# Two-layer attention and mixture-of-experts kernel: weight remainders on VectorE behind the slot table, scale and shift of the second attention at the evacuation of its transposes

## What was changed

All 24 remainders of the first layer's weights are computed by VectorE behind the slot table. In the second attention gamma and beta are held as columns (two values per partition); the normalised queries and keys are transposed as they are, two transposes each, and both are scaled and shifted where the transposes leave their banks: the queries by VectorE in four operations, with gamma and beta times a 0/1 column `half` that parts odd and even heads, the keys by ScalarE in two. The queries' transposes move up in TensorE's order, and the statistics of queries and keys move back in VectorE's.

```diff
-            def qk_affine(t):
-                pool.wait_ge(qk_norm, 2 * (t + 1))
-                pool.tensor_tensor(qkn[:, 0, :], qkn[:, 0, :], vec["q_gamma"][:], ALU.mult).then_inc(qk_scaled, 1)
-                pool.tensor_tensor(qkn[:, 1, :], qkn[:, 1, :], vec["k_gamma"][:], ALU.mult).then_inc(qk_scaled, 1)
-                wait(pool, qt_done, t)
-                pool.wait_ge(qk_scaled, 2 * t + 1)
-                for r in range(PAR):
-                    pool.tensor_tensor(q_odd_even[:, r], as_parity(qkn[:, 0, :])[:, r],
-                                       as_parity(vec["q_beta"][:])[:, r], ALU.add).then_inc(qk_ready, 1)
-                pool.wait_ge(qk_scaled, 2 * t + 2)
-                pool.tensor_tensor(qkn[:, 1, :], qkn[:, 1, :], vec["k_beta"][:], ALU.add).then_inc(qk_ready, 1)
...
+            def q_affine(t):
+
+                dve.wait_ge(qt_done, t + 1)
+                wait(dve, s_done, t)
+                for r in range(PAR):
+                    for c in range(KC):
+                        last = dve.tensor_scalar(qT[:, r * KC + c, :], PT[1][:, c * P:(c + 1) * P],
+                                                 q_cols[:, 0, r, c:c + 1], q_cols[:, 1, r, c:c + 1], ALU.mult, ALU.add)
+                last.then_inc(qt_ready, 1)
...
             def prepare_second():
                 dve.wait_ge(vec_loaded, nvec)
+                dve.tensor_reduce(half[:], ident[:].rearrange("p (m r w) -> p r m w", r=PAR, w=DH), AX.XY, ALU.add)
...
+                dve.drain()
+                for a, name in enumerate(("q_gamma", "q_beta")):
+                    for r in range(PAR):
+                        dve.tensor_scalar(q_cols[:, a, r, :], cols[name][:], half[:, r:r + 1], None, ALU.mult)
...
                     subtract(i, p, 3)
+                if on(i + 1):
+                    q_affine(i + 1)
                 if on(i - 2):
                     new_stats(i - 2, p)
                     dve.drain()
                     new_aggregate(i - 2, p)
-                if on(i + 2):
-                    qk_stats(i + 2)
                 if on(i - 1):
                     sums(i - 1)
-                if on(i + 2):
-                    dve.drain()
-                    qk_aggregate(i + 2)
                 if on(i + 4):
                     x_stats(i + 4, p)
...
                 if on(i + 4):
                     dve.drain()
                     x_aggregate(i + 4, p)
+                if on(i + 2):
+                    qk_stats(i + 2)
+                    dve.drain()
+                    qk_aggregate(i + 2)
...
-                act.copy(flat(kT), PT[0][:, D:2 * D]).then_inc(kt_ready, 1)
-
-            def qt(t):
-                act.wait_ge(qt_done, t + 1)
-                wait(act, s_done, t)
-                act.copy(flat(qT), PT[1][:]).then_inc(qt_ready, 1)
+                for c in range(KC):
+                    last = act.activation(kT[:, c, :], PT[0][:, D + c * P:D + (c + 1) * P], ACT.Identity,
+                                          bias=cols["k_beta"][:, c:c + 1], scale=cols["k_gamma"][:, c:c + 1])
+                last.then_inc(kt_ready, 1)
...
             def k_transpose(t):
-                pe.wait_ge(qk_ready, 3 * (t + 1))
+                pe.wait_ge(qk_norm, 2 * (t + 1))
...
-                for x in range(PAR * KC):
-                    last = pe.transpose(PT[1][:, x * P:(x + 1) * P], qpad[:, x * P:(x + 1) * P], ident[:])
+                for c in range(KC):
+                    last = pe.transpose(PT[1][:, c * P:(c + 1) * P], qkn[:, 0, c * P:(c + 1) * P], ident[:])
                 last.then_inc(qt_done, 1)
...
                     k_transpose(i + 1)
+                    q_transpose(i + 1)
                 if on(i + 3):
                     xn_transpose(i + 3, q)
...
-                if on(i + 1):
-                    q_transpose(i + 1)
                 if on(i):
                     weights_transpose(i, p, 0)
...
-                for k in range(16):
-                    high, low, raw = core.pieces(False)(k)
-                    pool.wait_ge(core.high_ready[0], k + 1)
-                    rest(pool, low, raw, high)
-                for k in range(2):
-                    high, low, raw = core.pieces(True)(k)
-                    pool.wait_ge(down_high, k + 1)
-                    rest(pool, low, raw, high)
...
             link(dve.tensor_copy(st["place"][:], found_id[:]))
-            for k in range(2, 8):
+            for k in range(16):
+                high, low, raw = core.pieces(False)(k)
+                dve.wait_ge(core.high_ready[0], k + 1)
+                rest(dve, low, raw, high)
+            for k in range(8):
                 high, low, raw = core.pieces(True)(k)
                 dve.wait_ge(down_high, k + 1)
                 rest(dve, low, raw, high)
```

More of the change, by code:

```diff
@@ L22 @@
 NJ = P // GRP
-QROW = D + DH
 VROW = 2 * DH
@@ L200, in attention @@
         rsum, osb, oT = sb("rsum", [P, H]), sb("osb", [P, D]), sb("oT", [P, KC, P])
-        xst, xmv, xrs = sb("xst", [P, 6]), sb("xmv", [P, 2, 2]), sb("xrs", [P, 2, 2])
+        xst, xmv, xrs = sb("xst", [P, 2, 6]), sb("xmv", [P, 2, 2]), sb("xrs", [P, 2, 2])
         nst, nmv, nvar, nrs = sb("nst", [P, 6]), sb("nmv", [P, 2, 2]), sb("nvar", [P, 2, 2]), sb("nrs", [P, 2, 2])
@@ L211, in attention @@
         else:
-            cols = {r: sb(r, [P, KC]) for r in ("ln_scale", "ln_bias")}
+            cols = {r: sb(r, [P, KC]) for r in ("ln_scale", "ln_bias", "q_gamma", "q_beta", "k_gamma", "k_beta")}
+            half, q_cols = sb("half", [P, PAR]), sb("q_cols", [P, 2, PAR, KC])
             spread, rw_raw, w_mean = sb("spread", [P, KC, P]), sb("rw_raw", [P, KC, E]), sb("w_mean", [P, 2, KC])
-            vec = {r: sb(r, [P, D]) for r in ("q_gamma", "q_beta", "k_gamma", "k_beta")}
-            qpad, qkn = sb("qpad", [P, PAR * QROW]), sb("qkn", [P, 2, D])
+            qkn = sb("qkn", [P, 2, D])
             qkst, qkmv, qkrs = sb("qkst", [P, 2, 6]), sb("qkmv", [P, 2, 2]), sb("qkrs", [P, 2, 2])
@@ L219, in attention @@
             xz = sb("xz", [P, 2, D])
-            q_odd_even = qpad[:].rearrange("p (r w) -> p r w", r=PAR)[:, :, 0:D].rearrange(
-                "p r (m w) -> p r m w", w=PAR * DH)[:, :, :, 0:DH]
         S = [core.bank[j] for j in range(NJ)]
@@ L233, in upto @@
             return n * (min(t, nt) if isinstance(t, int) else t)
-        def as_parity(ap):
-            return ap.rearrange("p (m r w) -> p r m w", r=PAR, w=DH)
         x_loaded = core.x_loaded
@@ L257, in attention @@
             xz_loaded = [sem("xz_loaded0"), sem("xz_loaded1")]
-            qk_mv, qk_var, qk_rstd, qk_norm, qk_scaled, qk_ready, floored = (
-                sem(s) for s in ("qk_mv", "qk_var", "qk_rstd", "qk_norm", "qk_scaled", "qk_ready", "floored"))
+            qk_mv, qk_var, qk_norm, floored = (sem(s) for s in ("qk_mv", "qk_var", "qk_norm", "floored"))
             qt_done, kt_done = sem("qt_done"), sem("kt_done")
@@ L303, in weights_and_vectors @@
                 else:
[L304 to L307, removed]
+                    for r, dst in cols.items():
+                        vector(dst, io[f"L1_{'ffn' if r.startswith('ln') else 'xattn'}_{r}"])
                     vector(rw_raw, moe.router.rearrange("(c p) e -> p c e", p=P))
@@ L345, in _ @@
             if not first:
-                pool.memset(qpad[:], 0.0).then_inc(init, 1)
                 pool.memset(floor[:], EPS).then_inc(init, 1)
@@ L440, in _ @@
             if not first:
-                pool.wait_ge(init, 5)
+                pool.wait_ge(init, 4)
                 pool.wait_ge(vec_loaded, nvec)
@@ L464, in body_second @@
                     qk_std(i + 1, 1 - p)
-                if on(i + 1):
-                    qk_affine(i + 1)
                 if on(i + 3):
@@ L486, in x_stats @@
                 dve.wait_ge(x_loaded[0], 16)
-                dve.bn_stats(xst[:], X[:, t, :] if first else xz[:, p, :])
+                dve.bn_stats(xst[:, p, :], X[:, t, :] if first else xz[:, p, :])
             def x_aggregate(t, p):
-                dve.bn_aggr(xmv[:, p, :], xst[:]).then_inc(x_mv, 1)
+                dve.bn_aggr(xmv[:, p, :], xst[:, p, :]).then_inc(x_mv, 1)
             def q_evacuate(t):
@@ L704, in qk_normalise @@
                 wait(act, kt_done, t)
-                wait(act, qk_ready, 3 * t)
+                wait(act, qt_done, t)
                 for a in range(2):
@@ L805, in body_second @@
                     kt(i + 1)
-                    qt(i + 1)
                 if on(i):
@@ L1770, in laid_out @@
         a = a.reshape(H, DH)[HEADS].reshape(KC, P).T
-    elif name in ("L0_xattn_bq", "L0_xattn_bk", "L1_ffn_ln_scale", "L1_ffn_ln_bias"):
+    elif name in ("L0_xattn_bq", "L0_xattn_bk", "L1_ffn_ln_scale", "L1_ffn_ln_bias",
+                  "L1_xattn_q_gamma", "L1_xattn_q_beta", "L1_xattn_k_gamma", "L1_xattn_k_beta"):
         a = a.reshape(KC, P).T
```

## What the kernel has to compute

```python
# first experts: E = 4, F = 1024, two experts per token
h = silu(einsum('td,edf->etf', xf, w1)) * einsum('td,edf->etf', xf, w3)
out = einsum('te,etd->td', gates, einsum('etf,efd->etd', h, w2))
# second attention: 16 heads of 16
qp = _layernorm(q @ Wq, q_gamma, q_beta)
kp = _layernorm(k @ Wk, k_gamma, k_beta)
vp = v @ Wv
attn = softmax(einsum('bqhd,bkhd->bhqk', qh, kh) * scale)
x = einsum('bhqk,bkhd->bqhd', attn, vh).reshape(B, S, D)
return x @ Wo + bo
```

## Baseline

| | us |
|---|---|
| measured, median of 3 runs | 2129.19 (2128.51 to 2130.2) |
| the profiled execution's own time | 2130.4 |
| its span | 2128.7 |
| TensorE busy | 1871.6 (88%) |
| VectorE busy | 1158.0 (54%) |
| ScalarE busy | 840.2 (39%) |
| GpSimd busy | 892.2 (42%) |
| mean granted TensorE clock | 0.943 |

### One profiled run, no edit

How to read it: one execution, slowest core, us unless ns; L and a number is a source line. 1 busy time by engine, 2 the same in 40 slices (tenths; PEclk the granted TensorE clock), 3 DMA queues, 4 the chain that set the end, 5 groups by cost and what they waited for, 6 DMA issues and landing times. The chain is left out here.

```text
span 2128.7 us, 49449 instructions
## 1 busy us (share of the span) xinstructions
PE 1871.6 (88%) x14620; PEld 1583.7 (74%) x14621; DVE 1158.0 (54%) x2712; ACT 840.2 (39%) x1757; POOL 892.2 (42%) x1471
## 2 busy tenths in 40 slices
PE   5999994379999999999985999999739988999997
PEld 4888883258888888888874677777538766888886
DVE  4787876963343333333333666666466664444443
ACT  2766665402222222222222666666532242222222
POOL 4877775502332323333223555555233322333333
PEclk9999997559999999999997999999869998999999
DMA  6511110201111111111114711111012213333332
GB/s 207 189 42 38 43 40 24 79 8 28 30 25 29 27 27 30 25 30 27 27 20 137 245 63 50 59 52 57 24 56 74 76 63 45 54 54 54 54 51 42
DMA packets 116454, 122.61 MB, mean 58 GB/s; under 512 B 21056, under 2 KB 105536, under 8 KB 116384
## 3 DMA queue, kind: packets, MB, share of 16 engines
q1 hardware_dynamic: 90224, 86.37, 12.9%
q0 software_dynamic: 26160, 35.34, 9.8%
HBM read 64.65 MB, written 48.63 MB: 53 GB/s over the span
## 5 line engine op out<-in xcount | busy, mean ns | idle before, releaser
L57 DVE TENSOR_TENSOR f0r_hT_low<-bank,f0r_hT_high 128x512 fp32r<-128x512 f32 x134 | 92.6, 691 | 335.7 <-ACT f0r_hT_high L1530 335.7
L1520 ACT ACTIVATE f0r_sg<-bank 128x512 f32<-128x512 f32 x134 | 80.0, 597 | 473.8 <-PE bank L1447 473.8
L1447 PE MATMUL bank<-high,f0r_xT_high 128*128 x536 | 180.7, 418 | 8.2 <-issue 7.5
L733 ACT COPY a_weightsT<-bank 128x512 f32<-128x512 f32 x256 | 147.5, 589 | 74.0 <-PE bank L900 71.0
L1447 PE MATMUL bank<-low,f0r_xT_high 128*128 x536 | 167.9, 395 | 0.0
L1447 PE MATMUL bank<-high,f0r_xT_low 128*128 x536 | 167.3, 393 | 0.0
L728 ACT ACTIVATE a_scores<-a_scores 128x512 f32<-128x512 f32 x256 | 161.4, 642 | 11.4 <-POOL a_scores L394 10.4
L900 PE MATMUL bank<-ident,a_scores 128*128 128x128 f32 x1024 | 155.5, 280 | 2.9 <-issue 2.5
L1673 POOL TENSOR_TENSOR f0r_turn_taken<-eps 128x1 f32<-128x1 f32 x67 | 12.8, 192 | 336.3 <-DVE f0r_index L1603 336.3
L394 POOL TENSOR_TENSOR a_scores<-a_scores,a_mx 128x512 f32<-128x512 f32 x128 | 131.7, 1039 | 46.7 <-DVE a_mx L529 46.7
L1520 ACT ACTIVATE f1r_sg<-bank 128x512 f32<-128x512 f32 x71 | 42.5, 598 | 251.7 <-PE bank L1447 251.7
(11 more groups left out here) (279 smaller groups left out, 4891.6 us busy)
## 6 DMA issues: line engine op xcount, KB each, us to landing
f1r_xin<-slots_in SPq DMA_DIRECT2D x71, 128.0 KB, 2.0
slots_in<-a_zeros SPq DMA_DIRECT2D x32, 258.0 KB, 2.6
a_ctxT<-ctx SPq DMA_DIRECT2D x64, 128.0 KB, 2.1
raw<-L_ffn_w SPq DMA_DIRECT2D x2, 4096.0 KB, 16.3
X<-a_xw SPq DMA_DIRECT2D x64, 128.0 KB, 2.0
sums<-a_xw SPq DMA_DIRECT2D x32, 128.0 KB, 1.9
raw_down<-L_ffn_w SPq DMA_DIRECT2D x1, 4096.0 KB, 18.9
rows<-r_rows SPq DMA_DIRECT2D x32, 128.0 KB, 1.7
```

Of the source, the lines that this page charges most:

```text
L57: return dve.tensor_tensor(out, whole, high.bitcast(F32), ALU.subtract)
L733: act.copy(PTs[:, j % 2, :], PT[j % 2][:]).then_inc(pt_copied, 1)
L1447: last = pe.matmul(out, lhs(a, c), w(b, c), start=start and number == 0 and c == 0, stop=stop and number == 2 and c == chunks - 1)
L1520: act.activation(sg[:, r, :], Gb[r][:], ACT.Silu).then_inc(silu_done, 1)
```

## On the chip

| | before | after |
|---|---|---|
| median of four executions, us | 2129.05 | 2095.53 |
| lowest to highest, us | 2128.51 to 2130.2 | 2094.59 to 2102.69 |
| span of the profiled execution, us | 2128.7 | 2101.0 |
| VectorE / GpSimd busy, us | 1158.0 / 892.2 | 1187.5 / 757.0 |
| first router: VectorE's first operation to the first expert's gather index, us | 105.97 | 91.77 |

A forecast was written before the change was run, and what follows sets the result against it. VectorE's serial chain was taken to bound the first router, TensorE the second attention. From 2129.2 us, 14.6 (router), 19 (tiles) and 3 (pipeline fill) were taken off: 2092.6 us; predicted 2092 us, range 2080 to 2106.

The forecast's parts named there:

- The router, forecast 14.6 us less: First router, bound by VectorE's serial chain: about 35 us removed, 20.7 us of remainders added, net 14.6 us less.
- 35 us of VectorE's chain: First router: 18 stretched VectorE operations take together 39.7 us, unstretched an estimated 4.4 us, so about 35 us go.
- 18 remainders moved behind the table: First router, VectorE's tail: 18 added remainders at 1.15 us each, 20.7 us.
- TensorE bounds the second attention: Second attention: TensorE is the bound, busy some 92% of it, at full clock.
- 0.6 us a tile, 19 us in all: Second attention, 32 tiles: fewer transposes and no wait for evacuated queries save 0.6 us per tile, 19 us in all.
- the two transposes saved: Second attention: each tile loses two of four query transposes, 0.60 us for four, so 0.3 us less.
- the wait ahead of the scores: Second attention, between transposes and scores: the wait for evacuated queries, 0.24 us idle, up to 0.47, should vanish.
- 3 us at the pipeline's fill: Second attention: filling the pipeline without GpSimd's affine chain, and smaller vector loads, may give 3 us.
- The rival, VectorE's queue as the bound: Second attention: VectorE's in-order queue bounds the loop, 1.12 us per tile adds 36 us, 2141 us; slower given 0.02.
- 2.38 us in which VectorE idled once a tile: Second attention: VectorE idles 2.38 us ahead of the statistics, where the added copies were expected to fit.
- the four scaled copies: Second attention: VectorE takes four scaled copies per tile, about 1.1 us by estimate.

## Looking back

### Why the prediction was nearly right, and where its steps missed

The changed kernel took 2095.53 us where 2092 was forecast, in a range of 2080 to 2106; before it took 2129.05. The main cause is in two parts, shown one at a time. With the remainders moved alone the kernel took 15.7 us less (2115.68 against 2131.37), with the second attention changed alone 19.9 us less (2111.52 against 2131.37). In the first, the gain comes from VectorE's chain, 34.8 us shorter without GpSimd's remainders beside it, against 20.4 us of added work behind it; in the second, from a tile that takes 11.25 us in place of 11.87. That the total came within 4 us of the forecast is in part luck: the medians differ by 33.5 us, but in the two traces the touched phases gave 14.2 and 16.1 us, 30.3 in all, where 36.6 were forecast for them.

**The router, forecast 14.6 us less: right, 14.2 in the trace.** The forecast said that small VectorE operations take about as long as one remainder of GpSimd while GpSimd works, that 35 us of VectorE's chain are lost so, and that 18 remainders moved behind the table cost 20.7 us. The chain from the first stretched operation to the slot table fell from 50.60 to 15.84 us, 34.8 less, and the remainders behind the table grew from 6.9 to 27.3 us, 20.4 more. That it is GpSimd, and not something else beside the chain, was shown by holding GpSimd's remainders back behind the table: the chain took 15.84 us, as in the changed kernel, and the stretching appeared where GpSimd now worked. The kernel then took 1.0023 of the time before, 4.4 us more. So the gain needs both: the chain freed, and the work on VectorE, which does a remainder in 27.42 / 24 = 1.14 us where GpSimd takes 2.34. The Trainium skill, page "SBUF — State Buffer", section "Who interferes with whom", says that a VectorE instruction with two SBUF inputs, or a copy in a two-port mode, and a GpSimd instruction that reads SBUF shut each other out for a whole instruction, and that a reduction never takes part. The trace agrees: a subtraction with two inputs in SBUF took 2.13 us, and 0.29 without GpSimd beside it, the reductions 0.29 both times. The Trainium skill, page "GPSIMD Engine Reference", section "3.1 Elementwise — side-by-side cycle accounting", measures GpSimd 1.96 times slower on a two-input addition of 2048 elements; here it is 2.34 / 1.14 = 2.05 times at 1024.

**TensorE bounds the second attention: right as a mechanism.** With a second pair of transposes put into the changed loop a tile took 0.18 us more for 0.22 us of TensorE work. TensorE is not busy all the time, though: in the changed kernel it still waits 0.7 us a tile for copies that ScalarE makes (15.2 us in 21 tiles).

**0.6 us a tile, 19 us in all: the rate was right, one of its terms and the total were not.** The rate was 0.62 us (11.87 to 11.25). The forecast took 0.3 us for the two transposes saved, half of a row that says 0.60 for four, and about as much for the wait ahead of the scores. The starts of neighbouring groups lie 0.22 us apart for a pair, since the end of one overlaps the next: that term was mis-sized. The wait ahead of the scores gave 0.31 us (0.84 to 0.53 from the transposes before them), and some 0.1 us came from smaller places that no run names. The rate came out so close because they made up for the transposes' too large price, and that is luck. Over the phase the total fell short. From the first scores to the last the traces have 361.9 us before and 347.0 after, 14.9 us less, where 31 x 0.62 = 19.2 could be had. The forecast left out what a faster loop runs into: three 4 MB loads of the next weights hold up the small loads of context tiles, TensorE idled once for 2.82 us (0.57 in the kernel before), and its granted clock fell from 1.00 to 0.50, from 2.4 to 1.2 GHz, for some 3 us behind the wait. With these loads set further apart that was gone: from the first scores to the last it took 341.5 in place of 347.0 us, 20.3 less than before, and the kernel took 36.9 us less than before in place of 33.5.

**3 us at the pipeline's fill: right way, size not settled.** From the phase's start to the first scores the traces have 33.9 us before and 32.5 after, 1.5 us less. But this stretch differs between traces of kernels that do nearly the same work in it: 33.9 to 34.1 us in three with the second attention as before, 30.4 to 32.5 us in five with it changed. So the gain is 1.5 us in this trace, and up to 3.7 us between others.

**The rival, VectorE's queue as the bound: it did not come true, but it was nearer than forecast.** The forecast leaned on 2.38 us in which VectorE idled once a tile, and put the four scaled copies at 1.1 us; they took 1.36. With them done twice, 1.36 us more, a tile took 1.00 us more and the kernel 2122.93 us against 2131.37 before: about 0.4 us of slack were left. The idle time told more than that: in the changed kernel VectorE still idles 0.50 us ahead of the copies and 1.29 us ahead of the update of `x`, and with the copies doubled it still idles 0.6 and 0.8 us a tile at these two places. It waits there for TensorE's results, and the time could not be spent on the added work.

What stays open: 5.8 us of the medians' difference, since the profiled execution was the slowest of its kind; 0.1 us of the 0.62 us a tile; and what the fill is worth.

### What to carry to other kernels

Where two engines shut each other out, read the cost from operations of one form on both sides of the other engine's last instruction: a scan step at 2.35 us and the next one at 0.23 us told the gain of the move to half a microsecond. Count then what the moved work costs at its new place, since freeing the chain alone gave nothing (ratio 1.0023) while the slower engine kept the work. Do not read idle time of an in-order engine as slack: 2.38 us of it a tile carried 1.36 us of added work, and 1.36 us more cost 1.00. Price TensorE's saved work by the distance of starts, not by a group's duration, and when a loop gets faster look at which bulk transfers now fall on its small loads.

### What the runs showed of the hardware that was not expected

- A 128 KB store issued behind a 4 MB load on SyncE's queue sat 11.18 us at issue and held up the small loads behind it; in the kernel before it sat 9.21 us. TensorE's idle time of 2.82 us that followed was itself followed by a granted clock of 0.50 for some 3 us; after 0.57 us of idle time, before the change, the clock stayed at 1.00.
- A scaled and shifted copy of 128 x 128 from a bank, with both factors as columns, takes VectorE 0.40 us, and four in a row take 1.36 us; ScalarE takes 0.81 us for two, where a plain copy of both at once took 0.38 us.
- The exclusion works both ways for throughput: with both engines on remainders VectorE's six took 19.69 us in place of 6.90, and GpSimd's eighteen 47.3 us where 18 x 2.34 = 42.1 us would be its own pace.
